# A recurrent stage reordered by batch, and the last batch of an attention's closing chain cut into two runs

**Profiler page.** The page is one execution under the profiler, slowest core; times in us unless marked ns, Lnnn a source line. Parts: engine busy times, 40 slices in busy tenths (PEclk is TensorE's granted clock), DMA queues, the critical chain, the costliest instruction groups (busy, mean ns, idle before and its releaser), DMA issues.

```text
span 1142.4 us, 32326 instructions
## 1 busy us (share of the span) xinstructions
PE 1001.0 (88%) x13347; PEld 463.9 (41%) x13347; DVE 833.4 (73%) x1023; ACT 752.0 (66%) x1497; POOL 132.4 (12%) x416
## 2 busy tenths in 40 slices
PE   6799999782768999999899899999989999999964
PEld 2455455330333344444344344444434444344433
DVE  5446653536546999999779689978879997799412
ACT  3504446265431799998767689877779977699911
POOL 8100110000000000000102120010221001010000
PEclk8789999886877999999989899999999998899975
DMA  3753442100035132301000034200005410010000
GB/s 102 227 169 75 102 98 62 29 1 1 1 104 174 39 74 52 80 18 28 12 11 15 19 107 116 60 12 13 12 22 140 107 36 11 11 45 19 19 15 19
DMA packets 60386, 64.47 MB, mean 56 GB/s; under 512 B 17424, under 2 KB 39184, under 8 KB 60112
## 3 DMA queue, kind: packets, MB, share of 16 engines
q1 hardware_dynamic: 60240, 62.40, 20.6%
HBM read 27.06 MB, written 35.32 MB: 55 GB/s over the span
## 4 chain that ended last, share of the span: by engine, by line
DVE 48%; PE 38%; issue 5%; ACT 4%; DMA 3%; SPq 1%; POOL 0%; POOLq 0%; ACTq 0%; DVEq 0%
DVE nmf L1607 40%; PE wide L658 24%; PE bank L658 13%; DVE xcsq L1378 1%; DVE xp L1378 1%; ACT xcsq L1139 1%; DMA x<-xT 1%; ACT big L1139 1%; ACT L1139 1%; DVE xcsq L1387 1%; DVE big L1765 1%; ACT scr L1139 1%; SPq L433 1%; DMA KQs<-mw_dram 1%; DVE x L1378 1%
## 5 line engine op out<-in xcount | busy, mean ns | idle before, releaser
L1607 DVE TENSOR_REDUCE nmf<-wide 128x1 f32<-128x1024 f32 x512 | 591.0, 1221 | 50.5 <-PE wide L658 50.2
L1139 ACT ACTIVATE big<-wide 128x512 f32<-128x512 f32 x684 | 392.1, 602 | 92.9 <-PE wide L658 82.0
L658 PE MATMUL wide<-big,KQs 48*128 48x512 bf16 (+1 forms) x1376 | 358.8, 350 | 5.5 <-DVE nmf L1607 4.2
L658 PE MATMUL bank<-big,V 128*9 128x128 f32 x8192 | 328.8, 279 | 11.5
L658 PE MATMUL wide<-KQs,big 50*128 50x512 bf16 (+1 forms) x1036 | 273.2, 329 | 6.1 <-ACT big L1139 6.1
L658 PEld LDWEIGHTS bank<-big,V 128*9 128x9 f32 x8192 | 178.4, 91 | 239.4 <-ACT big L1139 194.2
L1139 ACT ACTIVATE big<-bank 128x512 f32<-128x512 f32 (+1 forms) x468 | 232.5, 515 | 45.2 <-PE bank L658 39.5
L658 PE MATMUL bank<-KQs,big 50*128 50x512 bf16 x340 | 133.0, 391 | 3.9 <-ACT big L1139 3.9
L1139 ACT ACTIVATE scr<-wide 128x380 f32<-128x380 f32 (+3 forms) x128 | 61.4, 487 | 84.2 <-PE wide L658 73.0
L658 PEld LDWEIGHTS wide<-KQs,big 50*128 50x128 bf16 x1036 | 70.3, 95 | 113.9 <-ACT big L1139 58.5
L1552 DVE TENSOR_REDUCE nmw<-wide 95x4 f32<-95x512 f32 (+1 forms) x96 | 60.7, 637 | 53.2 <-PE wide L658 52.3
(11 more groups left out here) (214 smaller groups left out, 813.1 us busy)
## 6 DMA issues: line engine op xcount, KB each, us to landing
o_dram<-big SPq DMA_DIRECT2D x128, 64.0 KB
big<-kf_dram SPq DMA_DIRECT2D x32, 200.0 KB
kf_dram<-scr SPq DMA_DIRECT2D x24, 256.0 KB, 3.3
qf_dram<-scr SPq DMA_DIRECT2D x24, 256.0 KB, 3.9
KQs<-qf_dram SPq DMA_DIRECT2D x32, 192.0 KB
ow_dram<-scr SPq DMA_DIRECT2D x32, 142.5 KB
big<-kw_dram SPq DMA_DIRECT2D x16, 275.0 KB
kw_dram<-scr SPq DMA_DIRECT2D x12, 352.0 KB, 5.6
```

The lines of the kernel that those rows point to most:

```text
L658: return nc.tensor.matmul(o, l, r, start=start, stop=stop, **kw)
L1139: return nc.scalar.activation(o, i, f, **kw)
L1607: nc.vector.tensor_reduce(nmf[:, i % 4, c:c + 1], wide[:, k:k + 2, :].rearrange("p g c -> p (g c)"), AX.X, ALU.max, negate=True).then_inc( ...
```

**Starting point.**

| what | value |
|---|---|
| median of 3 runs | 1139.51 us |
| the profiled execution's own time | 1144.26 us |
| its span | 1142.4 us |
| TensorE busy | 1001.0 us (88%) |
| VectorE busy | 833.4 us (73%) |
| ScalarE busy | 752.0 us (66%) |
| GpSimd busy | 132.4 us (12%) |

**Reference program.**

```python
# stage 0: windowed attention (16 heads, window 32, global token 0)
# stages 1 and 3: x + ternary-weight product
# stage 2: bidirectional gated linear recurrence
def _rglru(x, a_logit, Wx, bx, Wgx, bgx, Wga, bga, Wo, bo, reverse):
    a_expit = sigmoid(a_logit)
    x = x @ Wx + bx
    gate_x = sigmoid(x @ Wgx + bgx)
    gate_a = sigmoid(x @ Wga + bga)
    a = gate_a * a_expit
    xin = sqrt(1.0 - a * a) * (gate_x * x)
    h = linear_scan(a, xin, reverse)
    return h @ Wo + bo
xg = gelu(x)
x = (rglru(xg, fwd...) + rglru(xg, bwd...)) / 2 + identity
x = gelu(x) @ ld_W + ld_b + identity
# stage 4: two layers, each full softmax attention (16 heads) and then a
# mixture step: probs = softmax(h @ Wg); best = argmax(probs);
# mask = one_hot(best), cut at cap by a cumulative count over the tokens;
# out = (h @ We + be) * probs[best] where the token is kept
```

**Modification.** The recurrent stage gets a semaphore for each kind of step; the squares, half of the products with the root and the sum of both residuals go to GpSimd; roots, products, scans and output products are ordered by batch; the factor 0.5 and the output bias move into the addition and into the gelu. Where `RUNS` had a run for each batch and layer, the last batch of the last layer now has two runs of 512 columns, of which the first starts at slot 115; the last one has filler matmuls (`FILL`), its square on ScalarE and its addition on VectorE. The one-hot of the routing compares logits with their maximum. The windowed attention's key loads use the semaphores of the full attentions. The diff, cut to its core:

```diff
-RUNS = 4
+RUN_LAYER = (1, 1, 2, 2, 2)
+RUN_CHUNKS = ((0, 1), (2, 3), (0, 1), (2,), (3,))
+RUNS = len(RUN_CHUNKS)
...
+        ORDER = [(d, c) for b in range(B) for d in range(2) for c in (2 * b, 2 * b + 1)]
...
-                "we0": 24, "we1": 25, "exp": 25, "prob": 28, "onehot": 29, "count": 32, "gate": 37, "add": 39,
+                "onehot": 25, "exp": 26, "we0": 26, "we1": 27, "total": 28, "count": 29, "gate": 34, "add": 37,
-        START = tuple(4 * (ALL_SLOTS * (r + 1) // RUNS + (3 if r < 3 else 0)) for r in range(RUNS))
-        END = START[3] + TICK["add"] + 1
+        START = (4 * 35, 4 * 67, 4 * 99, 4 * 115, 4 * ALL_SLOTS)
+        LAST = RUNS - 1
+        END = START[LAST] + TICK["add"] + 1
+        FILL = {"sel": 26, "wo": 3, "mean1": 3, "var1": 6, "norm1": 4, "logits": 3, "gate": 8}
...
@@ SyncE: key loads of the windowed attention (load_group) @@
-                                     kw_dram[:, h, KW * b:KW * b + KW]).then_inc(opw_in[2 * g + odd], 16)
+                                     kw_dram[:, h, KW * b:KW * b + KW]).then_inc(op_in[2 * g + odd], 16)
                         sp.dma_start(qopw[r:r + KR, p0:p0 + 2, QW * b:QW * b + QW],
-                                     qw_dram[:, h, QW * b:QW * b + QW]).then_inc(opw_in[2 * g + odd], 16)
+                                     qw_dram[:, h, QW * b:QW * b + QW]).then_inc(op_in[2 * g + odd], 16)
...
@@ GpSimd @@
+            def recurrent():
+                pool.wait_ge(xn_ready, NC * 3)
+                for c in range(NC):
+                    pool.tensor_tensor(xch(x, c), xch(x, c), xn(c), ALU.add).then_inc(r_sum, 1)
+                for n in range(2 * NC):
+                    pool.wait_ge(r_decay, n + 1)
+                    a = rb[:, 1, 512 * n:512 * n + 512]
+                    pool.tensor_tensor(rc[:, 512 * n:512 * n + 512], a, a, ALU.mult).then_inc(r_square, 1)
+                for i, (d, c) in enumerate(ORDER):
+                    if c >= 2:
+                        n = NC * d + c
+                        pool.wait_ge(r_in, n + 1)
+                        pool.wait_ge(r_root, i + 1)
+                        g = rb[:, 0, 512 * n:512 * n + 512]
+                        pool.tensor_tensor(g, g, rc[:, 512 * n:512 * n + 512], ALU.mult).then_inc(r_drive, 1)
+
             for t in range(1, 5):
                 add_means(t)
+                if t == 2:
+                    recurrent()
 
             def chain(r, name):
-                b = r % 2
-                if name in ("square1", "square2"):
+                if name in ("square1", "square2") and r != LAST:
                     pool.wait_ge(mx_read, m_index[r, "mean" + name[-1]] + 1)
-                    for j in range(2):
...
@@ TensorE @@
-                            pe.wait_ge(op_in[2 * (GROUPS * b + h // 4) + h % 2], 32 * (1 + i // SLOTS))
+                            pe.wait_ge(op_in[2 * (GROUPS * b + h // 4) + h % 2], 32 * (2 + i // SLOTS))
...
+                def fill(r, count):
+
+                    if r == LAST:
+                        keep_busy(count, bk(7))
...
+                    chunks, layer = RUN_CHUNKS[r], RUN_LAYER[r]
+                    b, t0, tiles = chunks[0] // 2, 4 * chunks[0], 4 * len(chunks)
                     if name == "sel":
+                        fill(r, FILL["sel"])
...
                     if name in ("norm1", "norm2"):
+                        fill(r, FILL["norm1"])
                         pe.wait_ge(c_rstd, norms(r, name) + 1)
-                        for t in range(KT):
+                        for t in range(tiles):
...
+                        pe.wait_ge(pv_evac, UNITS + ALL_SLOTS)
...
+            def recurrent_in(d, c):
+                if d:
+                    pe.wait_ge(r_u, c + 1)
+                else:
+                    pe.wait_ge(r_gelu, c + 1)
+                mm(bk(4 + c), w("fb"[d] + "_x"), rg[:, 0, 512 * c:512 * c + 512]).then_inc(r_u_mm, 1)
+
             def recurrent():
+                def gates(d, c):
+                    n = NC * d + c
+                    pe.wait_ge(r_u, n + 1)
+                    if n >= 2:
+                        pe.wait_ge(r_gate, 2 * n - 2)
+                    u = rg[:, 1 + d, 512 * c:512 * c + 512]
+                    for j, name in enumerate(("_gx", "_ga")):
+                        mm(bk(2 * (n % 2) + j), w("fb"[d] + name), u).then_inc(r_gate_mm, 1)
+
+                def outs(d, b):
+                    pe.wait_ge(r_scan, 2 * b + d + 1)
+                    for c in (2 * b, 2 * b + 1):
+                        ins = mm(bk(c), w("fb"[d] + "_o"), rg[:, 1 + d, 512 * c:512 * c + 512], start=(d == 0), stop=(d == 1),
+                                 skip_group_check=True)
+                        if d:
+                            ins.then_inc(r_out_mm, 1)
+
                 pe.wait_ge(xn_ready, NC * 3)
-                n = 0
-                for d in range(2):
-                    p = "fb"[d]
-                    for c in range(NC):
-                        if d == 0:
-                            pe.wait_ge(r_act, c + 1)
-                        else:
-                            pe.wait_ge(r_act, R_U[0] + c + 1)
-                        mm(bk(c), w(p + "_x"), rg[:, 0, 512 * c:512 * c + 512]).then_inc(r_pe, 1)
-                    for c in range(NC):
-                        pe.wait_ge(r_act, R_U[d] + c + 1)
-                        if n >= 2:
-                            pe.wait_ge(r_act, R_G[(n - 2) // NC] + 2 * ((n - 2) % NC) + 2)
-                        u = rg[:, 1 + d, 512 * c:512 * c + 512]
-                        mm(bk(4 + 2 * (n % 2)), w(p + "_gx"), u).then_inc(r_pe, 1)
-                        mm(bk(5 + 2 * (n % 2)), w(p + "_ga"), u).then_inc(r_pe, 1)
-                        n += 1
-                pe.wait_ge(r_dve, R_SCAN)
                 for c in range(NC):
-                    mm(bk(c), w("f_o"), rg[:, 1, 512 * c:512 * c + 512], stop=False)
-                    mm(bk(c), w("b_o"), rg[:, 2, 512 * c:512 * c + 512], start=False).then_inc(r_pe, 1)
+                    gates(0, c)
+                    recurrent_in(1, c)
                 for c in range(NC):
-                    pe.wait_ge(r_act, R_GELU2 + c + 1)
-                    mm(bk(4 + c), w("ld"), rb[:, 0, 512 * c:512 * c + 512]).then_inc(r_pe, 1)
+                    gates(1, c)
+                pe.wait_ge(r_u, 2 * NC)
+                pe.wait_ge(r_gate, 4 * NC)
+                keep_busy(24, bk(7))
+                outs(0, 0)
+                keep_busy(5, bk(7))
+                outs(1, 0)
+                keep_busy(4, bk(7))
+                outs(0, 1)
+                outs(1, 1)
+                for c in range(NC):
+                    pe.wait_ge(r_gelu2, c + 1)
+                    mm(bk(4 + c), w("ld"), rb[:, 0, 512 * c:512 * c + 512]).then_inc(r_ld_mm, 1)
                 for c in range(NC):
                     track(c, 1, rb[:, 0, 512 * c:512 * c + 512])
...
+                    layernorm(stage, stage, lambda c: recurrent_in(0, c))
...
@@ ScalarE @@
+                    if name == "square1" and r == LAST:
+                        act.wait_ge(mx_read, m_index[r, "mean1"] + 1)
+                        for c in chunks:
+                            fn(xch(sq, c), xch(xc, c), ACT.Square).then_inc(c_square, 1)
...
+                def states(d, c):
+                    act.wait_ge(r_u_mm, NC * d + c + 1)
+                    fn(rg[:, 1 + d, 512 * c:512 * c + 512], bk(4 + c), ACT.Identity, bias=bcol("fb"[d] + "_bx")).then_inc(r_u, 1)
+
+                def gates(d, c):
+                    n = NC * d + c
+                    act.wait_ge(r_gate_mm, 2 * n + 2)
+                    for j, name in enumerate(("_bgx", "_bga")):
+                        fn(rb[:, j, 512 * n:512 * n + 512], bk(2 * (n % 2) + j), ACT.Sigmoid,
+                           bias=bcol("fb"[d] + name)).then_inc(r_gate, 1)
                 for c in range(NC):
+                    fn(rg[:, 0, 512 * c:512 * c + 512], xn(c), ACT.Gelu_apprx_tanh).then_inc(r_gelu, 1)
                 for c in range(NC):
+                    states(0, c)
                 for c in range(NC):
+                    gates(0, c)
+                    states(1, c)
+                for c in range(NC):
+                    gates(1, c)
+                for d, c in ORDER:
+                    n = NC * d + c
+                    act.wait_ge(r_square, n + 1)
+                    v = rc[:, 512 * n:512 * n + 512]
+                    fn(v, v, ACT.Sqrt, scale=-1.0, bias=ones[:, 0:1]).then_inc(r_root, 1)
+                for c in range(NC):
+                    act.wait_ge(r_y, c + 1)
+                    act.wait_ge(r_bias, 2)
+                    fn(rb[:, 0, 512 * c:512 * c + 512], rg[:, 0, 512 * c:512 * c + 512], ACT.Gelu_apprx_tanh,
+                       bias=eas[:, 3:4]).then_inc(r_gelu2, 1)
...
@@ VectorE @@
-                        tt(prob, logits, wide8(small(0)), ALU.subtract).then_inc(mx_read, 1)
-                    if name == "prob":
-                        dve.wait_ge(c_exp, r + 1)
```

(129 more changed lines are left out.)

127 lines of the change are left out of this document (49 added, 78 removed).

**Estimate beforehand.** The prediction saw the change acting in two stretches where no engine is full, the recurrent stage and the serial tail. Terms -20, -27.5, +10 and -1 sum to -38.5 us; with 2 kept back, it forecast 1103 us, range 1092 to 1118.

**Effect.** The edit saved 2.4% of the run time.

The changed kernel took 1112.14 us (median of 4 runs, 1108.72 to 1115.14); the kernel before, run beside it, 1139.95 us. The ratio is 0.9758, with a 95% interval of 0.9721 to 0.9794. The profiled execution took 1111.73 us over a span of 1110.0 us.

A forecast was written before the change was run, and what follows sets the result against it.

The forecast's parts named there:

- The recurrent stage: Stretch of roots, products, scans and output matmuls ahead of the full attention; reordering and moving squares to GpSimd gives -20 us.
- The last scan: In the recurrent stage: put at 273.5 instead of 283.7 us, a gain of 10.
- the rest: Recurrent stage after its last scan: about 9 us instead of 19, output matmuls partly hidden, the two last additions made one.
- kept 2 back: Allowance of 2 us against the summed gain, for GpSimd and VectorE slowing each other.
- The last chain: Serial tail from 1093 us: 512 columns, fillers, one-hot from logits and the moved addition together give -27.5 us.
- the five TensorE steps: In the last chain: with 512 columns and fillers keeping the clock up, each costs about 1.0 us, -13.5.
- the stretch from the logits' maximum to the count: In the last chain: one-hot from logits takes the exponential's 5.32 us wait and following products off the path, -6.
- the addition: In the last chain: moved to VectorE, 0.7 us replaces 2.48, -1.8.
- The additional run in the attention: Chunk 2 of the last layer inside the attention: some 7.5 us work, up to 0.9 waiting at a wide step, +10.
- The routing in the attention: Two routing operations less in three runs: -1 us.
- The strongest way to slower: Half-clock fillers delay their steps (+15), no more clock granted (+10), new run's steps stall the attention (+15): 1143 us.
- +9 forecast: Attention terms taken together: +10 us for chunk 2's run inside it, -1 for two routing operations less in three runs.

**Why the prediction was right on the whole, and where its steps missed.**

The prediction was 1103 us with a range of 1092 to 1118, and the kernel took 1112.14, down from 1139.95. The main cause of the outcome is three parts that gain and one that loses, each measured by a kernel of its own. The new recurrent stage alone made the kernel before 13.9 us faster (ratio 0.9881, 0.9839 to 0.9922). The routing from logits alone made it 12.5 us faster (0.9887, 0.9841 to 0.9933). Without the filler matmuls of the last run the changed kernel took 1121.3, 9.2 us more, of which its last chain shows 7.3. The fourth part lost: with the last batch kept in one run the otherwise changed kernel took 1103.8, so cutting it in two cost 8.3 us by the medians. -13.9 - 12.5 - 9.2 + 8.3 = -27.3, against -27.8 measured; each of the four is known only to some 5 us, so that the sum meets the measured time this closely is chance. In no run by themselves were the last run's addition on VectorE (0.69 us where GpSimd took 2.48) and its square on ScalarE.

Step by step:

- **The recurrent stage, -20 forecast, -17.2 to its own end.** The order of the work came out as forecast: squares off ScalarE's way, scans between the products, output products beside scans, no additional pass before the gelu. Its two halves did not come out in size. The last scan was to end 10 us sooner and ended 4.8 sooner, counted from the norm ahead of the stage; the rest was to shrink from 19 to 9 us and shrank from 19.2 to 6.9. Of the 5 us missing in the first half, 4 are instructions of VectorE that took longer beside GpSimd's: two products took 3.37 us beside them and 1.29 without, which is 1.9 more on the four products, and the four scans took 10.9 instead of 8.84, 2.1 more. GpSimd's own four products took 8.77. The forecast kept 2 us back for this. The Trainium skill, page "SBUF — State Buffer", section "Who interferes with whom", says that only the port pair shared by VectorE and GpSimd contends, and as an exclusive lock. Lengthened instructions on both engines in the same stretch, and a 0.69 us product that takes 1.75, agree with the two contending; no run took GpSimd's products away, and no row shows the lock itself. In the second half part of the gain is TensorE's clock: the mean granted clock is 0.92 in the new stage from 262 us on where it was 0.71, and before the change the first sixteen passes after the scans took 9.18 us, against 7.5 at the 1.88 us that four took elsewhere in the stage. The stage has fillers of its own, and no run separates them from the new order. A further 1.9 us went in the norm behind the stage: its root needs a table load that had been nearly covered by the slow last additions, and that the faster ones left open (VectorE waits 2.60 us before its first reciprocal, none before).
- **The last chain, -27.5 forecast (its terms add up to 27.8), -27.8 found.** Fillers holding the clock, half the columns, the one-hot off the exponential's way and the addition on VectorE came out close to what was summed: the five TensorE steps 13.0 us shorter (13.5 forecast), the stretch from the logits' maximum to the count 7.0 (6), the addition 1.8 (1.8). The granted clock was 0.97 where it had been 0.57. Without the fillers most steps took 2.05 us instead of 1.12 at a granted clock of 0.55.
- **The additional run in the attention, +10 forecast, +19.8 found: the step that failed.** The sum had 7.5 us of VectorE work and up to 0.9 us of waiting at a wide step. The work was there (6.7 us in the timeline); the waiting was what the sum had too small. VectorE, which had not waited for TensorE once in those slots, now waited 10.5 us. Part of it is the clock: ScalarE loads two tables around one root of 128x4, TensorE waits 2.28 us, and the granted clock falls to half for ten us. With nine filler matmuls put into that wait the clock stayed at full speed, and the run cost 14.8 us, of which 6.7 are work and 6.4 waits of VectorE's maxima for TensorE, in nine places of 0.3 to 2.3 us, the longest still behind the table loads. That these waits come from steps that take their turn in one ring of two entries is read from the program, and no run changed it. The Trainium skill, page "ScalarE: Activation LUTs", section "What ACT_TABLE_LOAD costs", has about 2.66 us for each switch of set, a drain included. Here both switches and the root between them took 2.83 us, from 1027.14 to 1029.97, so the measured 1.28 per load is what counts.
- **The routing in the attention, -1 forecast, -5.0 found.** Two operations less was the whole reckoning. The step that applies the gate now falls one pair of slots earlier, the pair that had held it (11.3 us) became an undisturbed one (9.14), and the pair that it moved into grew by less (12.9 to 13.4 us before, 13.7 after). This repeats in every kernel with the new routing, and it was not reckoned with. In the last chain the same edit took the stretch from the logits' maximum to the count from 9.07 to 3.97 us.
- **The strongest way to slower that the prediction named had three parts.** Two did not occur: the fillers did not run at half clock and delay what they lead (they ran at 0.22 us each), and the chip did grant more clock. The third, that each step of the new run holds the attention up for its serial latency, was priced at another 15 us and occurred by two thirds: 9.8 us above the forecast.
- **Luck.** The misses in the attention partly cancel: +9 forecast, +12.7 found. The additional run cost 9.8 us more than forecast, the routing gave 4.0 more, and another 2.4 came in pairs of slots behind table loads, whose time varies with the clock from kernel to kernel in unchanged code. Without these last two the time would have been near 1118, the upper end of the range (an estimate from the numbers above).

The forecast treated the cut of the last batch as a gain because it looked at the halved chain at the end (11.6 us shorter) and priced its other half by its work and hardly any waiting.

**What to carry to other kernels.**

Work moved from a serial tail into a full pipeline must be priced by what the pipeline's pace loses, and the rows for that are in the kernel before: in the attention, pairs of slots that carry steps of such a chain took 11 to 18 us where the others took 9.14. Where a chain waits on small results, fillers that hold TensorE's clock can be worth a good part of what halving the data is (7.3 against 11.6 us here), while the engine would have been idle. A table switch in the middle of a pipeline can cost twice, once by itself and once by the clock that falls behind it. Here a few matmuls into an idle PSUM bank took the second part away: 2.3 to 3.9 us at one place, and with all six such places of the attention filled the kernel took 1104.76 us instead of 1112.14. The uncut last batch together with these six was not run.

**What the runs showed of the hardware that was not expected.**

- A wait of TensorE of 2.28 us in an otherwise full stretch was followed by a mean granted clock of 0.69 and then 0.59, with matmuls of 0.60 us instead of 0.39 until about 1040, ten us in all; with 0.23 us of waiting it stayed at 1.00. The clock does not fall each time: the pair of slots with the first root in the attention took 16.01 us at a clock of 1.00 in the changed kernel, and 18.23 at 0.81 in the kernel that had fillers only in one wait of a much later run, so with the same code up to there.
- Identical code differs in time with the clock that it gets. A pair of slots in the last run of 1024 columns, with the same instructions, took 14.7 us at a granted clock of 0.88 in the changed kernel and 17.8 at 0.71 in the one without fillers in its last run. The runs of the kernel before spread from 1132.75 to 1146.82 us; that the clock is the reason for that was not shown. With fillers in all six waits of the attention for a root's table loads, the four runs lay within 5.0 us, but so did those of the kernel before with the new routing alone (1.5 us).
- GpSimd's products of 128x512 took 1.71 to 3.25 us each beside VectorE's scans and products, its squares 1.42 in the recurrent stage, and the same square inside the attention 1.04.
